# A GRU, quantized attention and expert kernel: convolution taps, slot order and router weights rearranged

## The edit

The routing weights go another way: the 16 rows of weights by token are written to DRAM once per block, and SyncE's queue loads them back for each routed chunk, broadcast over the partitions of each expert, into a ring of 4 buffers (`wt`). The selector matmuls and the three-part split of the weights on POOL fall away, and the freed PSUM bank becomes a third bank for the up products. All convolution taps run on VectorE. In TensorE's slots the attention steps stand ahead of the expert pieces for every tile; on POOL the order is router, attention, experts. The plan lets the product with the sigmoid stand at the earliest one slot behind the sigmoid while the GRU runs, counts ScalarE's work per slot, and tile 0 has slightly other slots.

```diff
-FIRST = Tile(7, 8, 9, 11, 12, 13, (14, 17, 20), 1, 1, 2, 3, 4, 24, 26, 27, 28, 28, (29, 30), 30, 31, (32, 33, 34, 35), 36)
+FIRST = Tile(6, 7, 8, 10, 11, 12, (13, 16, 19), 1, 1, 2, 3, 4, 23, 25, 26, 27, 28, (29, 30), 30, 31, (36, 37, 38, 39), 40)
...
+WR, WR_AFTER = 4, 3
...
-    ops = sum(.5 for at in BLOCK_AT if R_DIFF <= t - at <= R_C3)
+    ops = sum(.5 for at in BLOCK_AT if R_DIFF <= t - at <= R_C)
     for n in range(TILES):
         w, s = TILE_AT[n], t - STEPS * (n + 1)
         ops += sum(s == at for at in (w.stat, w.amax, w.mag, w.q, w.mag2, w.q2, w.x1))
         ops += sum(s == u + after for u in w.unit for after in (w.gt, w.v, w.mx))
-        ops += 2 * (n == TILES - 1 and s in w.conv)
+        ops += s in w.conv
...
-        any(any(s == u + w.sq for u in w.unit) or (n < TILES - 1 and s in w.conv) for n, w, s in tiles)
+        any(s in (w.amax, w.k2) or any(s == u + w.sq for u in w.unit) for w, s in tiles)
...
-        if pairs and done("u", pairs[0], t - 1) and t > BLOCK_AT[pairs[0] // NF] + R_CT:
-            c = pairs[0]
-            if c % NF == NSH or done("a", c - 1, t):
-                todo.append(Piece("c", pairs.pop(0), 0))
-                at["c"][c] = at["c"][c + 1] = t
-                credit -= 512
...
-            if g and not (t > BLOCK_AT[g.chunk // NF] and done("t2", g.chunk - 2, t)):
+            if g and not (t > BLOCK_AT[g.chunk // NF] and done("t2", g.chunk - 3, t)):
...
+            c = queue["w"][0] if queue["w"] else None
+            i = NR * (c // NF) + c % NF - NSH - WR if c is not None else 0
+            if c is not None and t > BLOCK_AT[c // NF] + R_CT and (i < 0 or done("a", routed[i], t)):
+                at["w"][queue["w"].pop(0)] = t
...
+        scalar = 0 if t >= T else attn_scalar(t)
+        for _ in range(2 - scalar):
             c = queue["split"][0] if queue["split"] else None
             if c is not None and done("t2" if c % NF < NSH else "a", c, t) and done("o", c - 2, t):
                 at["split"][queue["split"].pop(0)] = t
+                scalar += 1
...
-        if c is not None and done("u", c, t) and done("lo", c - 3, t - (t < T)):
+        if c is not None and (t >= T or scalar < 2) and done("u", c, t) and done("lo", c - 3, t - (t < T)):
...
-                     if done(after, c, t + 1) and (name != "a" or done("c", c, t + 1))]
+                     if done(after, c, t + (after != "sig" or t >= T)) and (name != "a" or done("w", c, t + 1 - WR_AFTER))]
...
+        def halves(c):
+
+            first = P * (c % NF - NSH)
+            cut = -first % EI
+            cut = cut if 0 < cut < P else P // 2
+            return [(first // EI, 0, cut), ((first + cut) // EI, cut, P)]
...
+            def weights(c):
+
+                i = routed(c)
+                if i >= WR:
+                    e.wait_ge(S["m_a"], i - WR + 1)
+                for ex, lo, hi in halves(c):
+                    e.dma_start(wt[lo:hi, i % WR, :], c_dram[c // NF, ex:ex + 1, :].broadcast_to([hi - lo, BLOCK])).then_inc(S[f"w_in{i % WR}"], 16)
...
+                for B in range(BLOCKS):
+                    if t == BLOCK_AT[B] + R_CT:
+                        e.wait_ge(S["r_cT_act"], B + 1)
+                        e.dma_start(c_dram[B], cT[:, :]).then_inc(S["c_out"], 16)
+                        e.wait_ge(S["c_out"], 16 * (B + 1))
+                for c in chunks_at(t, "w"):
+                    weights(c)
...
-                    e.wait_ge(S["r_c3"], B + 1)
+                    e.wait_ge(S["r_c"], B + 1)
                     if B < BLOCKS - 1:
                         e.wait_ge(S["hw_dve"], 2 * B + 3)
                     for t in range(2):
-                        mm = e.transpose(bA16[:, t * P:(t + 1) * P], c3[:, t, :], identb[:, :])
+                        mm = e.transpose(bA[:, t * P:(t + 1) * P], cp[:, t, :], identf[:, :])
...
-                    if part == 0 and c >= 2:
-                        e.wait_ge(S["m_t2"], c - 1)
+                    if part == 0 and c >= 3:
+                        e.wait_ge(S["m_t2"], c - 2)
                     low, xp = ((0, xc_hi), (1, xc_hi), (0, xc_lo))[i // NC]
-                    mm = e.matmul(bM[c % 2][:, 256 * g:256 * g + 256], w13s[:, f, low, g, i % NC, :], xp[:, xb, i % NC, :],
+                    mm = e.matmul(bM[c % 3][:, 256 * g:256 * g + 256], w13s[:, f, low, g, i % NC, :], xp[:, xb, i % NC, :],
...
-                if kind == "c":
-                    if j == NSH:
-                        e.wait_ge(S["r_cT_act"], B + 1)
-                    if routed(c) > 0:
-                        e.wait_ge(S["m_a"], routed(c))
-                    for d in range(2):
-                        mm = e.matmul(bC[:, 256 * d:256 * d + 256], selb[:, (j + d - NSH) * P:(j + d - NSH + 1) * P], cT[:, :],
-                                      start=True, stop=True)
-                    mm.then_inc(S["m_c"], 1)
...
-                    if TILE_AT[n] is CLOSE:
-                        attn(s, n)
+                    attn(s, n)
                 for piece in PE_AT.get(t, ()):
                     experts(piece)
-                for n, s in tiles_at(t):
-                    if TILE_AT[n] is not CLOSE:
-                        attn(s, n)
...
-                    e.activation(cT[:, :], bA16[:, 0:BLOCK], ACT.Copy).then_inc(S["r_cT_act"], 1)
+                        e.wait_ge(S["c_out"], 16 * B)
+                    e.activation(cT[:, :], bA[0:E, 0:BLOCK], ACT.Copy).then_inc(S["r_cT_act"], 1)
...
+                if s in w_.conv:
+                    k, behind = s - w_.conv[0], n // 2
+                    if k == 0:
+                        e.wait_ge(S["x1T_act"], n + 1)
+                        if behind > 0:
+                            if behind > 1:
+                                e.wait_ge(S["m_u"], NF * (behind - 1))
+                            if n % 2 == 0:
+                                e.wait_ge(S["halo_act"], behind)
+                    else:
+                        e.wait_ge(S["conv_sum"], KK * n + k)
                     for c in range(NC):
-                        src = x1T[:, c, n % 2 * P + NB * k:n % 2 * P + NB * k + P]
-                        dst = xc[:, n // 2 % 2, c, n % 2 * P:n % 2 * P + P]
+                        dst, src = xc[:, n // 2 % 2, c, n % 2 * P:n % 2 * P + P], x1T[:, c, n % 2 * P + NB * k:n % 2 * P + NB * k + P]
                         if k == 0:
-                            if c == 0:
-                                e.wait_ge(S["x1T_act"], n + 1)
-                                e.wait_ge(S["m_u"], NF * (n // 2 - 1))
-                            e.tensor_scalar(dst, src, cond[:, c, k:k + 1], None, ALU.mult).then_inc(S["conv_last"], 1)
+                            ins = e.tensor_scalar(dst, src, cond[:, c, k:k + 1], None, ALU.mult)
                         else:
-                            e.wait_ge(S["conv_last"], NC * (k - 1) + c + 1)
                             ins = e.scalar_tensor_tensor(dst, src, cond[:, c, k:k + 1], dst, ALU.mult, ALU.add)
-                            if k < KK - 1:
-                                ins.then_inc(S["conv_last"], 1)
-                            elif c == NC - 1:
-                                ins.then_inc(S["conv_sum"], KK - 1)
+                    ins.then_inc(S["conv_sum"], 1)
...
+                    e.tensor_tensor(cp[:, :, 0:E], rt[:, 7, :, 0:E], by_token(5), ALU.mult).then_inc(S["r_c"], 1)
...
-                    d = (c % NF - NSH) % 2
-                    e.wait_ge(S["m_c"], routed(c) // 2 + 1)
+                    i = routed(c)
+                    e.wait_ge(S[f"w_in{i % WR}"], 32 * (i // WR + 1))
                     e.wait_ge(S["m_t2"], c + 1)
-                    e.tensor_tensor(act[:, c % 3, :], bC[:, 256 * d:256 * d + 256], act[:, c % 3, :], ALU.mult).then_inc(S["m_a"], 1)
+                    e.tensor_tensor(act[:, c % 3, :], act[:, c % 3, :], wt[:, i % WR, :], ALU.mult).then_inc(S["m_a"], 1)
...
-                if s in w_.conv and n < TILES - 1:
-                    k, behind = s - w_.conv[0], n // 2
-                    if k == 0:
-                        e.wait_ge(S["x1T_act"], n + 1)
-                        if behind > 0:
-                            if behind > 1:
-                                e.wait_ge(S["m_u"], NF * (behind - 1))
-                            if n % 2 == 0:
-                                e.wait_ge(S["halo_act"], behind)
-                    else:
-                        e.wait_ge(S["conv_tap" if k == 1 else "conv_sum"], 4 * n + 1 if k == 1 else 3 * n + k - 1)
-                    behind_vector(t)
-                    own = xc[:, n // 2 % 2, :, n % 2 * P:n % 2 * P + P]
-                    for c in range(NC):
-                        ins = e.tensor_scalar((own if k == 0 else tap)[:, c, :], x1T[:, c, n % 2 * P + NB * k:n % 2 * P + NB * k + P],
-                                              cond[:, c, k:k + 1], None, ALU.mult)
-                    ins.then_inc(S["conv_tap"], 1)
-                    if k > 0:
```

(72 more changed lines are left out.)

24 lines of the change are left out of this document (7 added, 17 removed).

## What the kernel has to compute

```python
x = x + attn(gru(cond, x))          # x: (4, 256, 256); GRU over 256 steps, state (4, 256)
x = x + ffn(conv(x, cond))          # depthwise causal convolution, 4 taps; the taps are cond

def cell(h, x):                     # 256 steps, one after the other
    i_r, i_z, i_n = split(x @ W_ih + b_ih); h_r, h_z, h_n = split(h @ W_hh + b_hh)
    r, z = sigmoid(i_r + h_r), sigmoid(i_z + h_z)
    n = tanh(i_n + r * h_n)
    return (1 - z) * n + z * h

def attn(x):                        # per token; ternary weights, 8 bit activations
    gate, up = split(bitlinear(x, w_gate, norm_gate))       # 256 -> 2 x 704
    return bitlinear(gate * sigmoid(gate) * up, w_down, norm_down)

def ffn(x):                         # 1024 tokens, 16 experts of width 176, top 6, all computed
    scores = softmax(x @ gate_w.T)
    combine = topk_6(scores) / (sum + 1e-20)                # 0 for the experts not chosen
    out = sum_e combine[:, e] * ((silu(x @ w1[e].T) * (x @ w3[e].T)) @ w2[e].T)
    return out + swiglu(x, shared weights of width 352)
```

## The kernel as it stood

| | before |
|---|---|
| median of 3 runs | 636.8 us |
| profiled execution, its own time | 640.72 us |
| span in the profile | 638.9 us |
| PE busy | 572.4 us (90%), 10526 matmuls |
| VectorE (DVE) busy | 398.1 us (62%) |
| ScalarE (ACT) busy | 265.8 us (42%) |
| POOL busy | 258.9 us (41%) |
| chain that ended last | PE 67%, DVE 10%, POOL 8%, issue 6%, ACT 6%, DMA 2% |
| last GRU step starts its matmuls at | 523 us |

### One profiled run, no edit

One profiled execution on the slowest core, in us unless ns is written; L12 is line 12 of the kernel. 1 busy time (PEld: TensorE's weight loads), 2 busy tenths in 40 slices (PEclk: granted clock), 3 DMA queues, 4 the chain that ended last, 5 costly groups with the idle time before them and its releaser, 6 DMA issues.

```text
span 638.9 us, 25809 instructions
## 1 busy us (share of the span) xinstructions
PE 572.4 (90%) x10526; PEld 524.5 (82%) x10526; DVE 398.1 (62%) x1719; ACT 265.8 (42%) x1223; POOL 258.9 (41%) x496
## 2 busy tenths in 40 slices
PE   7899977677679899999998999999989888899997
PEld 5798866556569798899998989989979787799996
DVE  4657756556546466677666767766757455575554
ACT  4455555445423344354333544444435233332332
POOL 0344445565541323624523237245332254533332
PEclk8655555555556699999988999989989799999999
DMA  8333352311200001000000010010000000000000
GB/s 324 115 119 117 118 163 81 94 52 53 68 3 2 3 3 36 3 3 16 24 2 19 5 35 4 3 35 4 4 1 28 3 3 1 1 2 18 1 1 16
DMA packets 12726, 25.26 MB, mean 40 GB/s; under 512 B 1984, under 2 KB 5184, under 8 KB 12480
## 3 DMA queue, kind: packets, MB, share of 16 engines
q1 hardware_dynamic: 12176, 22.83, 10.9%
q10 hardware_dynamic: 432, 0.79, 0.4%
HBM read 19.82 MB, written 3.80 MB: 37 GB/s over the span
## 4 chain that ended last, share of the span: by engine, by line
PE 67%; DVE 10%; POOL 8%; issue 6%; ACT 6%; DMA 2%; POOLq 0%; SPq 0%; DVEq 0%; ACTq 0%
PE bM L605 18%; PE bR L501 12%; PE bZ L501 10%; PE bO L634 9%; PE bN L509 6%; DVE h L895 3%; PE bM L483 2%; ACT steps L704 2%; PE bA L551 2%; DVE h L898 1%; PE bC L483 1%; PE bO L483 1%; ACT h_mul L701 1%; DVE act L1056 1%; PE bA L565 1%
## 5 line engine op out<-in xcount | busy, mean ns | idle before, releaser
L501 PE MATMUL bR<-h,whh_hi 128*128 128x16 f16 x2048 | 150.3, 175 | 42.7 <-DVE h L895 38.1
L605 PE MATMUL bM<-xc_hi,w13s 128*128 128x256 f32 x800 | 184.2, 306 | 4.6 <-DVE act L1059 4.4
L501 PEld LDWEIGHTS bR<-h,whh_hi 128*128 128x128 f16 x2048 | 112.1, 100 | 72.1 <-DVE h L895 58.0
L1226 POOL TENSOR_TENSOR act_lo<-act,act_hi 128x256 fp32r<-128x256 f32 x100 | 73.6, 737 | 162.0 <-ACT act_hi L770 80.9
L605 PEld LDWEIGHTS bM<-xc_hi,w13s 128*128 128x128 f32 x800 | 132.8, 201 | 7.8 <-DVE act L1059 6.9
L699 ACT ACTIVATE n_mul<-bR 128x8 f32<-128x8 f32 x256 | 46.0, 180 | 178.5 <-PE bR L501 177.9
L501 PE MATMUL bZ<-h,whh_hi 128*128 128x16 f16 x2048 | 117.7, 172 | 0.0
L605 PE MATMUL bM<-xc_lo,w13s 128*128 128x256 f32 x400 | 104.6, 302 | 0.8 <-POOL xc_lo L1206 0.8
L875 DVE TENSOR_TENSOR_SCAN n_sum<-n_mul,bN 128x24 f32<-128x24 f32 x256 | 51.5, 201 | 80.3 <-ACT n_mul L699 78.4
L501 PEld LDWEIGHTS bZ<-h,whh_hi 128*128 128x128 f16 x2048 | 98.9, 99 | 0.0
L895 DVE TENSOR_TENSOR_SCAN h<-h_mul,steps 128x24 f16<-128x24 f32 x256 | 58.7, 229 | 55.6 <-ACT steps L704 55.2
(11 more groups left out here) (202 smaller groups left out, 1145.6 us busy)
## 6 DMA issues: line engine op xcount, KB each, us to landing
stage<-in_w SPq DMA_DIRECT2D x37, 256.0 KB, 2.7
gi_scratch<-gis SPq DMA_DIRECT2D x7, 384.0 KB, 3.1
gi<-gi_scratch SPq DMA_DIRECT2D x7, 384.0 KB, 3.2
wgf<-in_wgT SPq DMA_DIRECT2D x1, 1408.0 KB, 10.2
xt<-in_xtok SPq DMA_DIRECT2D x8, 128.0 KB, 3.1
out<-x SPq DMA_DIRECT2D x8, 128.0 KB, 1.8
whf<-in_w_hh ACTq DMA_DIRECT2D x1, 768.0 KB, 4.5
wf<-in_w_ih SPq DMA_DIRECT2D x2, 384.0 KB, 6.7
```

The lines of the kernel that those rows point to most:

```text
L501: mm = e.matmul(wide(sums, slot, c), wt[:, k, g * D + c * P:g * D + (c + 1) * P], h16[:, part, 12 * k + 2:12 * k + 12:3].rearrange("p (w b ...
L605: mm = e.matmul(bM[c % 2][:, 256 * g:256 * g + 256], w13s[:, f, low, g, i % NC, :], xp[:, xb, i % NC, :], start=(i == 0), stop=(i == 5))
L1226: e.tensor_tensor(act_lo[:, c % 2, :], act[:, c % 3, :], act_hi[:, c % 2, :].bitcast(F32), ALU.subtract).then_inc(S["m_lo"], 1)
```

## A guess before measuring

The prediction took TensorE to bound the kernel from about 200 us to the end. Its sum was 636.8 - 10.7 (selector matmuls) - 3.5 (attention first) - 3 (third bank, weight chain) + 2.5 (taps) = 622 us, likely 613 to 631.

## Measured

The edit saved 6.4% of the run time.

The changed kernel takes 596.84 us (median of four runs, 596.2 to 599.33) against 637.34 us for the kernel before on the same chip: a ratio of 0.936 with a 95% interval of 0.9311 to 0.9409. It is 40.5 us faster, where 14.8 us were forecast. The profiled execution after took 597.17 us, with a span of 595.3 us; the one before took 640.72 us, 3.4 us more than its kernel's median, so what the profiles show of the gain is up to 3 us more than the medians do.

The account below looks back on a forecast made before the run.

Parts of the forecast that it names:

- TensorE bounds the kernel, idle for a few per cent only.: From about 200 us to the end TensorE sets the time, idle a few per cent in most stretches; looser at 500 to 560 us.
- The 88 selector matmuls are worth 10.7 us.: Taking 88 selector matmuls off TensorE, at 0.12 us each by their spacing from 600 us on, saves 10.7 us.
- the slots keep their column budget and the work leaves the tail: Recurrence slots get no shorter; more expert work is done before the recurrence ends, so the tail has less left.
- The shorter weight chain and the third bank give 3 us.: Parts of TensorE's 4.4 us wait on the product and 4.1 us behind VectorE's and POOL's splitting end: 3 us together.
- The taps cost 2 to 3 us on VectorE.: Seven more tiles' taps give VectorE 19 us of work in 28 slots, charged at 2 to 3 us.
- The strongest way to the other side: Taps stand ahead of the recurrence's next scan on late VectorE; all 19 us land on the slots, giving about 639 us.
- Attention first in TensorE's slots gives 3 to 4 us in the tail.: At 500 to 560 us the last tile's chain shortens, saving 3 to 4 of TensorE's 8.5 us idle.
- The weights by DMA stayed hidden: Routing weights loaded by DMA come three slots ahead and stay hidden behind the shared chunks.
- 30 us behind the sigmoid: VectorE's wait behind the sigmoid, 32 us before the change, was taken as mostly slack.

## Afterwards

### Why the prediction was wrong

The prediction had the direction right and the cause wrong. It gave 622 us with a range from 613 to 631 us; the kernel takes 596.84 us. A slot below is one step of the recurrence.

**The main cause.** The kernel got faster in the main because TensorE no longer stands still in a few slots of the recurrence waiting for chains of small operations on POOL, and because its clock no longer falls to half behind those waits. The other way in which POOL held the recurrence up, its additions standing in VectorE's way, went with the taps. With only three edits on the kernel before (the routing weights written by VectorE without POOL's four splitting operations and without their low parts, all convolution taps on VectorE, POOL's attention links ahead of its expert work) the kernel took 606.09 us against 639.33 us, a ratio of 0.9463 (0.941 to 0.9516), of the whole change's 0.936 (0.9311 to 0.9409). All 88 selector matmuls were still in that kernel. In the profile before the change 18 slots of the recurrence behind slot 97 ran with a granted clock under 0.95 and took 53.4 us; in the one after it none did, and the same slots took 34.8 us. Of these 18.6 us, 3.4 us are in five slots whose clock fell without a long wait ahead. And a few us are the chance of one execution: a kernel with the same recurrence, different in the tail alone, had five such slots in its profile and started the last step 3.4 us later.

**"TensorE bounds the kernel, idle for a few per cent only."** This is the step that failed. It was read from the busy share of long windows. The few per cent between 201 us and the last step were 17.1 us of idle time, and the change left 2.9 us of them; the prediction looked at 8.5 us of idle time, from 500 to 560 us. A slot at half the clock counts as busy all through: slot 102 was 2.59 us of busy TensorE before and 1.87 us after, with 41 and 43 matmuls. The granted clock stood in the same row; one window that the prediction quoted, 500 to 520 us, had 0.74, and it was put down to the attention chain's idle time alone, though the recurrence ran until 523.6 us. The prediction looked for the loose part in the tail, while in the profiles 40.2 of the 43.6 us lay in the recurrence.

**"The 88 selector matmuls are worth 10.7 us."** No run shows any of it. With 88 matmuls of the same width put back in the changed kernel, and the plan shifted by them, it took 590.11 us, a ratio to the kernel before of 0.9207 (0.9169 to 0.9244), faster than without them. The prediction was right that the slots keep their column budget and the work leaves the tail, and wrong that less work in the tail makes a shorter one. The last tile's attention, a chain through four engines, sets the tail's first 40 us or so: the last block's router matmuls came 43.0 us behind the last step's scan before and 42.5 us after. The leftover expert work only fills that time. The tail held 832 matmuls before and 744 after, and shortened by 3.4 us in all; with the 88 put back it held 832 again and was 107.2 us long instead of 111.9 us. With less work TensorE ran about 150 matmuls from 505 to 535 us instead of about 250, and its clock fell twice. How much of the difference is the clock and how much the shifted plan stays open.

**"The shorter weight chain and the third bank give 3 us."** That these waits cost time was right, the size was not, as the clock behind a wait was left out. The wait list showed 4.1 us behind POOL's splitting from 290 us on, and the prediction took part of it. With the split alone taken out of POOL, the kernel took 627.67 us against 641.04 us (ratio 0.9792, 0.9735 to 0.9849). A 2.9 us wait in slot 101 made four slots 6.0 us longer. Of the third bank the traces show that the matmuls' wait for the product went from 4.4 to 0.3 us; it was not run alone.

**"The taps cost 2 to 3 us on VectorE."** They gave time back. With the taps alone moved the kernel took 631.92 us against 641.04 us (ratio 0.9867, 0.9807 to 0.9927). Before, while POOL added one tap to the next (0.72 us), VectorE's last small operation of the recurrence step stood for as long: 0.72 instead of 0.18 us in slots 87 to 89, which took 2.2 us each before and 1.66 us after. It took over 0.5 us in 11 slots before, in ten of them beside such an addition, in none with the taps moved and in one after. The page SBUF — State Buffer of the Trainium skill, section SBUF: two separate sides, calls the port pair that VectorE and GpSimd share "an exclusive lock, not a bandwidth split", held for a whole instruction by whichever engine starts first. The traces agree for these additions: where one began just behind VectorE's operation (slots 127, 190, 217, 253), that operation took its usual 0.17 to 0.18 us. They do not for POOL's operations on one element a partition: in six slots before, one with two inputs of about 0.56 us in the profile lay over the whole of VectorE's operation and left it at 0.17 to 0.18 us. Not all of the 9 us is shown to be the taps' doing: slots 154 to 156 took 8.7 us before and 6.1 us with the taps moved, because the clock did not fall there, but it did not fall there either with the taps on POOL and the split of the weights alone taken out (6.3 us). The strongest way to the other side, that all the taps' time lands on the slots, did not happen: two operations of VectorE a tap (0.34 us each) took the place of three on POOL (two of 0.60 us and one of 0.73 us), and the recurrence's last step started 7.8 us earlier.

**POOL's order was left out of the sum.** The change puts POOL's router and attention work ahead of the experts' low parts (act minus its rounded high part, which TensorE multiplies too). The prediction named it nowhere, and it was the largest single part: alone it brought 619.83 us against 641.04 us (ratio 0.9664, 0.9623 to 0.9705). It also had a price in the tail, where the low part that TensorE waits for now stands behind nine links of the last tile. With the order turned back in the tail alone, the profile's tail was 107.5 us instead of 111.9 us.

**"Attention first in TensorE's slots gives 3 to 4 us in the tail."** The last block's router came only 0.5 us earlier (42.5 instead of 43.0 us behind the last step's scan). POOL's new order took time there: with it turned back in the tail alone, the router came at 39.0 us, 4.0 us earlier than before the change. So the term may have been of the right size and was eaten by a part that was not in the sum; TensorE's order was not run alone. In the recurrence, three slots of tiles whose attention used to stand behind the expert matmuls (122, 167, 250) went from 8.1 to 5.3 us together, and none of the three edits moved them, which fits this part too.

**What held.** The weights by DMA stayed hidden: VectorE waited for them three times, 3.8 us in all. Its 30 us behind the sigmoid are still there in a kernel that is 40 us faster, which fits their being slack.

**What stays open.** The three edits leave about 1% (6 to 7 us) of the whole change unexplained by a run: TensorE's order, the third product bank, the products' later place in the plan and the first tile's slots were not run alone. Slots 0 to 86 were 7.4 us shorter after the change, 5.2 us with the three edits and 3.6 us with POOL's order alone, and were not taken apart further. Where the clock falls differs from one execution to the next: seven executions of the kernel before took 636.7 us, with a mean granted clock of 0.834, to 642.7 us, with 0.816. And the longest slow stretch is in every kernel of this case: from about 20 us to 201 us before and 184 us after, the granted clock was 0.50.

### What to carry to other kernels

Read the granted clock beside every busy share, and cut the windows at the kernel's own steps: a step that is three times as long as its neighbours, with slow ones behind it, is worth more than a per cent of idle time everywhere. Price a wait of an otherwise full TensorE with the slow stretch behind it, which here doubled it (2.9 us of waiting, 6.0 us of time). Where a clock falls in one profile and not in the next, compare more executions before a change in that stretch is put down to an edit. Before work is taken off an engine, ask what sets the end of that stretch; where another engine's chain does, less filling work may even cost time.

### What the runs showed of the hardware

After a wait of 2.9 us TensorE's granted clock read 0.50 (1.2 of 2.4 GHz) in two full slots and part of the next, although 41 and more matmuls a slot were running; in the tail after, a wait of 2.85 us had the same effect until about 515 us. The page Advanced Engine Details and Errata of the Trainium skill, section Clock Domains, says that the array's clock is gated to 1.2 GHz when it is idle, and the traces agree for these two waits. Less expected was that the clock fell without such a wait too: before the change it read 0.76 and 0.51 in slots 209 and 210, where the longest wait nearby was 0.9 us, and 0.54 and 0.50 in slots 154 and 155, where it was 0.4 us. And it read 0.50 from 20.4 to 201.3 us, with TensorE busy for 82% of that time.

POOL can hold VectorE up. An operation on 8 elements a partition with two inputs, 0.18 us alone, took 0.60 to 0.74 us in ten slots in which POOL had begun to add two inputs of 256 elements; where POOL's addition began just behind it, it took 0.17 to 0.18 us, and so it did under POOL's operations with two inputs of one element.

A single-element operation on POOL is far from free. The nine links at 504 us took 0.19 to 0.57 us each, and with the gaps between them 3.7 us, as long as two slots of the recurrence; an elementwise operation on 256 elements a partition took 0.73 us.
